# Beside layer 0, the GRU candidate's product two quarter-slots behind the gates in place of one

**Profile.** One profiled execution on the slowest core, in us unless ns is written; L12 is line 12 of the kernel. 1 busy time (PEld: TensorE's weight loads), 2 busy tenths in 40 slices (PEclk: granted clock), 3 DMA queues, 4 the chain that ended last, 5 costly groups with the idle time before them and its releaser, 6 DMA issues.

```text
span 580.0 us, 27122 instructions
## 1 busy us (share of the span) xinstructions
PE 549.9 (95%) x11868; PEld 405.8 (70%) x11868; DVE 326.9 (56%) x1050; ACT 268.9 (46%) x939; POOL 128.7 (22%) x460
## 2 busy tenths in 40 slices
PE   8778789899999999999999999989999999999997
PEld 7657456666667656666656666556599899898996
DVE  4773365656345355455555582678695763765414
ACT  3353363665565456565565566647623323312110
POOL 3210124322222222222222210000301411412410
PEclk9998999999999999999999999989999999999999
DMA  9999900000200201011110207342203003002000
GB/s 239 311 327 154 99 8 5 4 5 5 77 3 7 76 19 63 3 25 55 44 37 4 74 7 147 79 73 95 94 2 110 5 6 110 6 7 111 8 1 9
DMA packets 55375, 36.44 MB, mean 63 GB/s; under 512 B 29993, under 2 KB 48985, under 8 KB 54745
## 3 DMA queue, kind: packets, MB, share of 16 engines
q1 hardware_dynamic: 52848, 33.93, 24.0%
q10 hardware_dynamic: 2408, 0.78, 0.7%
HBM read 34.06 MB, written 0.64 MB: 60 GB/s over the span
## 4 chain that ended last, share of the span: by engine, by line
PE 78%; DVE 9%; issue 5%; DMA 3%; ACT 2%; SPq 1%; POOL 1%; DVEq 0%; POOLq 0%
PE Y L1559 32%; PE U L1559 32%; PE HH L1559 5%; PE ZR L1559 4%; PE M L1559 4%; DVE acc_a L950 2%; DMA l_bc<-dw 2%; DMA l_dn<-L_cond_W2e_dram 1%; DVE x L942 1%; DVE rh L950 1%; DVE cmp_a L942 1%; DVE product L942 1%; DVE h_gru L1034 0%; DVE cmp_b L942 0%; ACT cand_keep L769 0%
## 5 line engine op out<-in xcount | busy, mean ns | idle before, releaser
L1559 PE MATMUL U<-l_x,l_up 128*32 128x256 f32 x2048 | 137.4, 382 | 0.0
L791 ACT ACTIVATE gated<-U,b1T 128x256 f32<-128x256 f32 x256 | 106.5, 472 | 0.0
L673 POOL TENSOR_SCALAR blend<-zr_s 128x8 f32<-128x8 f32 x128 | 27.1, 212 | 219.0 <-ACT zr_s L765 219.0
L1559 PEld LDWEIGHTS U<-l_x,l_up 128*32 128x32 f32 x2048 | 60.5, 112 | 19.7 <-issue 0.8
L773 ACT ACTIVATE h<-ZR,rnn_b 128x8 f32<-128x8 f32 x128 | 34.2, 267 | 80.3 <-PE ZR L1559 80.3
L1559 PE MATMUL Y<-gated,l_dn 128*32 128x256 f32 x1024 | 68.7, 384 | 0.4 <-DVE product L942 0.4
L1034 DVE TENSOR_TENSOR_SCAN h_gru<-blend,cand_keep 128x16 f32<-128x16 f32 x128 | 25.1, 196 | 76.9 <-ACT cand_keep L769 59.0
L769 ACT ACTIVATE cand_keep<-HH 128x8 f32<-128x8 f32 x128 | 22.9, 179 | 90.1 <-PE HH L1559 89.8
L1559 PEld LDWEIGHTS HH<-rh,gru_u 128*32 128x32 f32 x1024 | 27.0, 108 | 45.3 <-DVE rh L950 38.9
L1559 PE MATMUL U<-scaled_hi,l_up_hi 128*128 128x256 f32 x192 | 57.5, 299 | 0.0
L1559 PE MATMUL U<-scaled_lo,l_up_hi 128*128 128x256 f32 x192 | 54.2, 282 | 0.0
(11 more groups left out here) (271 smaller groups left out, 1160.6 us busy)
## 6 DMA issues: line engine op xcount, KB each, us to landing
l_bc<-dw SPq DMA_DIRECT2D x4, 1536.0 KB, 6.5
stage<-L_ffn_W_dram SPq DMA_DIRECT2D x4, 768.0 KB, 14.3
w_raw<-L_ffn_W_dram SPq DMA_DIRECT2D x12, 256.0 KB, 6.6
l_bc<-dmix SPq DMA_DIRECT2D x9, 256.0 KB, 4.0
l_bc<-dmix SPq DMA_DIRECT2D x3, 768.0 KB, 5.7
l_up<-L_ffn_W_dram SPq DMA_DIRECT2D x1, 2048.0 KB, 11.5
l_up<-L_ffn_w_dram SPq DMA_DIRECT2D x1, 2048.0 KB, 13.8
l_weighted<-dmix SPq DMA_DIRECT2D x3, 512.0 KB, 6.2
```

What stands on the lines that cost most here:

```text
L673: nc.gpsimd.tensor_scalar(z_part, zr_s[:, 0, :], 0.5, 0.5, ALU.mult, ALU.add)
L791: last = nc.scalar.activation(gated[:, n % 4, h * N:(h + 1) * N], U[n % 2][:, h * N:(h + 1) * N], ACT.Gelu, bias=b1T[:, col:col + 1])
L1559: return nc.tensor.matmul(out, lhsT, rhs, start=start, stop=stop, skip_group_check=shared)
```

**Old kernel.**

| What | Value |
|---|---|
| time, median of 3 runs | 586.46 us |
| the profiled execution's own time | 581.77 us |
| its span | 580.0 us |
| TensorE matmul busy | 549.9 us (95%) |
| VectorE busy | 326.9 us (56%) |
| ScalarE busy | 268.9 us (46%) |
| GpSimd busy | 128.7 us (22%) |
| granted TensorE clock, mean | 0.994 |
| first and last candidate product beside layer 0, about | 60.8 us and 126 us |
| TensorE matmul busy, 60.5 to 82 us | 16.43 of 21.50 us |
| TensorE matmul busy, 82 to 104 us | 20.78 of 22.00 us |
| TensorE matmul busy, 104 to 127 us | 20.28 of 23.00 us |

**Reference program.**

```python
x = x + _L0_ffn_ref(_L0_cond_ref(x, ...), ...)        # token by token, no recurrence
...
def step(h, xs):                                      # layer 1's conditioning, 128 times
    xzt, xrt, xht = xs
    z = jax.nn.sigmoid(xzt + h @ U_z + vz)
    r = jax.nn.sigmoid(xrt + h @ U_r + vr)
    hh = jnp.tanh(xht + r * h @ U + vh)
    h_new = (1.0 - z) * h + z * hh
    return (h_new, h_new)
x = x + _L1_ffn_ref(<GRU over x>, ...)
```

**Change tried.** A step still takes three quarters. The gates stay in the first; the candidate's product, with its tanh on ScalarE and the scan (and the copy of a finished half chunk) on VectorE, stands in the third in place of the second. The next step's gates then stand one quarter behind it in place of two. Slots from 44 on are unchanged.

```diff
 def beat(n, quarter):
 
     g = 4 * (n - GRU_SLOT) + quarter
-    if not GRU_SLOT <= n < A_START or g // 3 >= CT or g % 3 == 2:
+    if not GRU_SLOT <= n < A_START or g // 3 >= CT or g % 3 == 1:
         return None, None
     return (g // 3, None) if g % 3 == 0 else (None, g // 3)
```

**After the run.** Slower: a run takes 0.71% more time than it did.

| | before | after |
|---|---|---|
| time, median of 20 runs each | 584.5 us | 588.7 us |
| ratio after to before, 95% interval | | 1.0071 [1.0045, 1.0098] |
| profiled execution: its time, its span | 581.77, 580.0 us | 585.92, 584.2 us |
| the same comparison again, 23 and 12 runs | 586.4 us | 587.2 us |
| its ratio, 95% interval | | 1.0027 [0.9994, 1.0060] |

The first comparison makes the kernel slower by some tenths of a per cent; the second, with fewer runs, can't be told from no difference. The two intervals overlap from 1.0045 to 1.0060, which is 2.6 to 3.5 us of 584.5 us. In the first comparison single executions of the unchanged kernel spread from 580.0 to 588.0 us, so the trace has to say where the time is. A ratio leaves out the slow runs (those over 1.5% above the fastest of the same kernel), so it need not be the ratio of the two medians beside it.

The account below looks back on a forecast made before the run. The prediction took TensorE, nearly full and working in order, to bound the 32 GRU steps through its products and idle time. The terms -5.4 + 4.8 + 2.0 gave about +1.5 us, so 588 us, range 583 to 594 us.

Parts of the forecast that it names:

- The 5.4 us that TensorE stood idle for `rh`: TensorE's idle time before the candidate product; with two quarters covering that trip, 0.3 us to spare, all 5.4 us would go.
- 0.15 us a step for the new `h`: TensorE idle before the next gates: a 0.77 us trip covered by only 0.62 us, 4.8 us in 32 steps.
- about 2 us more behind side operations: Estimated extra TensorE idle time where ScalarE or VectorE is in a side operation as the candidate arrives.
- The way from the candidate's start to the end of `h`: Candidate product to new `h`, forecast as 0.72 us, with some 0.05 us more until the next product starts.
- the way from the candidate to the next gates: The second trip of a GRU step; two quarters of side products, 0.89 us, were said to cover it before.
- The cost of a step: In the GRU beside layer 0, a step costs its own products plus TensorE's idle time before candidate or gates.
- The way to the other side: VectorE's and ScalarE's side work seldom meets the second trip: some 2 us new idle against 5.4 us gone, 583 us.

**Why the prediction was right or wrong.**

The prediction said 588 us, 1.5 us over before, within 583 to 594 us. Measured were 588.7 us (before 584.5 us beside it, ratio 1.0071 [1.0045, 1.0098]) and in a repeat 587.2 us (586.4 us, ratio 1.0027 [0.9994, 1.0060]). The direction held, in the first comparison clear of noise, and so did the range; the size was too small by about half in the place where it can be read, 1.5 us against 2.8 us. That 588 us lies so near 588.7 us is partly luck: it was counted from 586.5 us, the median of 3 runs, and the median of 20 was 584.5 us.

**The main cause.** The change makes the GRU's loop longer: it puts a second quarter of side work in front of a candidate that is ready, and what comes free on the way to the next gates is less than that. Beside layer 0 each step waits for the one before, and TensorE, ScalarE and VectorE each serve it in order between side operations. Over the 24 steps from 7 to 31, 47.53 us before and 49.70 us after (49.83 us in a repeat), the candidate product came later after `rh` by 0.275 us a step (0.072 to 0.347 us), 6.6 us in all, and the candidate's tanh later after its product by 0.125 us, 3.0 us in all. (Without ScalarE's table loads in either kernel the second was 0.053 us, 0.317 to 0.370 us, so over half of it came from two loads.) Given back were 1.4 us between tanh and scan (GpSimd's `keep`, for which the scan had waited 11.1 us, is now mostly done in time: 1.2 us), 1.7 us from `h` to the gates, 2.1 us from the gates to their tanh and 1.7 us from there to `rh`. That is +9.6 and -6.9 us; with 0.5 us less in the operations' own durations it makes the 2.2 us. Steps 0, 1, 5 and 6 add 0.6 us (7.93 to 8.51 us, and 8.52 us in the repeat). Together they are some 2.8 us, which lies in both intervals of the times; steps 2 to 4 hold gaps that moved from trace to trace and are left out.

**No engine alone is to blame.** With TensorE's candidate product moved alone the 24 steps took 1.30 us more, and with ScalarE's and VectorE's part moved alone 1.94 us more. Two of three moved cost 2.16 us (TensorE and VectorE) and 2.88 us (TensorE and ScalarE). An operation kept early on one engine brings its own link back and makes another longer: with ScalarE's tanh kept in the second quarter the gates' tanh came 0.427 us after their product in place of 0.313 us, and with VectorE's scan kept there `rh` came 0.177 us after that tanh in place of 0.070 us. The reading is that the engine waits for the candidate and does its side work later, which the next gates or `rh` then meet.

**Step by step.**

- The 5.4 us that TensorE stood idle for `rh`, put down to VectorE's side work, would go: right that they went, and TensorE's matmuls had no wait for `rh` left. But two of the 13 waits, 1.1 us, came right behind a table load of ScalarE, which held up the gates' tanh; with the loads left out the steps that hold them took 1.83 us in place of 2.39 us.
- TensorE would stand idle 0.15 us a step for the new `h`, 4.8 us, and about 2 us more behind side operations, 6.8 us in all: this is the term that was mis-sized. TensorE's matmuls waited 9.0 us for `h` in 21 times (9.3 us in the repeat). So idle time grew by 3.6 us where 1.4 us were forecast. The way from the candidate's start to the end of `h` had been taken as 0.72 us from one step, and that step was the shortest of the 24 before, whose mean was 0.90 us. With the change the mean was 0.94 us (0.72 to 1.89 us), and TensorE's wait for `h` in these steps 7.5 us, 0.31 us a step. The estimate of 2 us for side operations named no table load: the longest way, 1.89 us, and the longest wait, 1.27 us, belong to a step where a load of 1.28 us stands in front of the candidate's tanh. Without the loads that step and its like (9 and 21) cost only 0.05 us more than before, against 0.77 us with them.
- Before, the way from the candidate to the next gates would be covered by two quarters of side products: half right. TensorE's matmuls showed no idle time there, but its weight loads waited for `h` 15 times, 4.5 us in all, and in 18 of the 24 steps the gates' product followed `h` by at most 0.13 us. So `h` and the end of the two quarters came at about the same time, and the loop had no slack on this side either. That TensorE is nearly full hid it: a busy share says nothing on whether the loop is waited for.
- The cost of a step would be its own products and TensorE's idle time before the candidate or the gates: this left out that GpSimd's `keep` bound the scan before, 11.1 us in 20 times. In those steps an earlier candidate was worth nothing, which is one reason why moving it later cost less than its 0.275 us a step.
- The way to the other side was that side work on VectorE and ScalarE would seldom meet the candidate's way: on ScalarE it met it, and the tanh came 0.125 us later on the mean, 0.053 us without the table loads. On VectorE it did not: the scan came 0.06 us sooner after the tanh, as `keep` no longer held it.

**What stays open.** About a third of the 24 steps' loss, 0.72 us in the two steps that hold one, is tied to the table loads by taking them out of both kernels; the sum over the 24 steps fell by 0.58 us only, as another step of the changed kernel took 0.42 us longer in that trace. Moving them behind the candidate's tanh got nothing back (50.03 us), since the gates' tanh then waited. The other two thirds are spread over the steps, and no run removes them without bringing another delay; that the two quarters of products on TensorE are the largest single piece is read from the links, not isolated. The times of the runs with one or two of the three parts moved (ratios 1.0016 to 1.0053, intervals of 0.3 to 0.4% to either side) are too wide to rank them.

**What to carry to other kernels.**

In a recurrence (a loop in which each step waits for the last) that is threaded through side work on several engines, lay out the whole loop (each wait from one operation's end to the next one's start, on every engine) and not only the idle time of the fullest engine: filling put ahead of one product is paid where it exceeds the latency there, and idle time taken away on one side came back larger on the other. Take a latency from the mean over many steps: one step, here the shortest of 24, gave 0.72 us for a way of 0.90 us. Look for the longest side operation that can land in front of a ready operation, here a 1.28 us table load, before taking a mean of the side work. And where single executions spread by 8 us, compare period by period: these repeated within 0.01 us in nearly all steps, while the starts of the stage moved by several microseconds.

**What the runs showed of the hardware.**

- TensorE had gaps of 1 to 3 us in the first 75 us, in which the profile shows no semaphore that it waited for. Their times moved, and the first `rh` came at 60.5 to 66.6 us. Their places did not: in all ten traces each gap of over 0.9 us, the one at the start aside, stands at one of ten places in the order of TensorE's matmuls, 125 to 128 matmuls apart, though not every place has one in every trace. The page of before counts 93 packets on the queue of kind "instruction" (the row below) for 11868 matmuls, one for 128. They are of 16 KB, and each of these gaps ended 1.2 to 2.0 us after such a packet had landed (before: landed at 69.05 us, gap from 68.18 to 70.51 us). So TensorE seems to have waited there for its instructions, which no run tests. One of the places lies in step 3 of the GRU and one in most traces in step 2, which is the likely reason that steps 2 to 4 don't repeat.

```profile
q8 instruction: 93, 1.52, 1.1%
```

- TensorE's granted clock fell to 1.2 GHz for a few microseconds in some executions and not in others of the same kernel: 0.92 on the mean of 60.5 to 82 us in one trace of the change and 1.00 in the next, with a gap of 2.4 us in TensorE's work from 69.0 us ahead of it in the first, and one of 1.9 us at 67.9 us in the second. The kernel before had a gap of 2.3 us at 68.2 us and kept 1.00; the change without table loads had one of 2.1 us at 68.2 us and fell to 0.81 and 0.76 on the mean of 68 to 72 and 72 to 76 us.
- The two table loads inside the 24 steps, 1.28 us each, took about 1.3 us of ScalarE each, from the end of the operation before to the start of the one behind.
